# Moving TensorE's wait for the rounded identity from the head of its program to its first use

### What is the reference?

```python
def attention_layer(query, key_value, Wq, bq, Wk, bk, Wv, bv, Wo, bo, gamma, beta):
    Q = split_heads(query @ Wq.T + bq)
    K = split_heads(key_value @ Wk.T + bk)
    V = split_heads(key_value @ Wv.T + bv)
    scores = jnp.einsum('bhqd,bhkd->bhqk', Q, K) / np.sqrt(32)
    attn = jax.nn.softmax(scores, axis=-1)
    ctx = jnp.einsum('bhqk,bhkd->bhqd', attn, V)
    x = query + merge_heads(ctx) @ Wo.T + bo
    mu = jnp.mean(x, axis=-1, keepdims=True)
    var = jnp.mean(jnp.square(x - mu), axis=-1, keepdims=True)
    return (x - mu) / jnp.sqrt(var + 1e-5) * gamma + beta

x = attention_layer(x, ctx_1024, *layer0)
x = attention_layer(x, ctx_1024, *layer1)
```

### What was edited?

The wait for the rounded identity leaves the head of TensorE's program and goes into `turn_maxima`, in front of the first turn (first head group, first pair). Nothing else is moved. The first wait that TensorE then meets is that of `first_split` in the first V projection.

```diff
             def turn_maxima(v, pair):
 
+                if v == 0 and pair == 0:
+                    pe.wait_ge(ident_rounded, 1)
                 pe.wait_ge(max_done, v * (2 * GROUP) + 4 * (pair + 1))
                 for qt in range(2):
                     mm = nc.tensor.matmul(sc[0:2, qt, SPAN:SPAN + QH], row_max[0:QH, pair, qt, :], ident[0:QH, 0:QH],
...
-            pe.wait_ge(ident_rounded, 1)
             for it in items():
                 for g in range(UNITS):
                     u = it.i * UNITS + g
```

### What does the profiler show before the change?

How to read it: one execution, slowest core, us unless ns; L and a number is a source line. 1 busy time by engine, 2 the same in 40 slices (tenths; PEclk the granted TensorE clock), 3 DMA queues, 4 the chain that set the end, 5 groups by cost and what they waited for, 6 DMA issues and landing times. The chain is left out here.

```text
span 1498.6 us, 31386 instructions
## 1 busy us (share of the span) xinstructions
PE 1439.8 (96%) x10944; PEld 1377.9 (92%) x10944; DVE 969.9 (65%) x1457; ACT 1073.3 (72%) x2354; POOL 1054.8 (70%) x936
## 2 busy tenths in 40 slices
PE   5899999999999999999999999999999999999995
PEld 5799999999999999999999999999999999999983
DVE  3456675756657576676766657666575766757664
ACT  3577776777777777777777777777776777777763
POOL 2477776767768676777777778677786767777663
PEclk9799999999999999999999999999999999999998
DMA  6566656556556556566466575566556457456532
GB/s 167 94 133 117 141 111 130 109 103 155 104 124 133 102 126 124 126 143 153 108 139 151 125 143 128 88 145 105 125 111 123 106 103 156 96 120 131 103 64 56
DMA packets 141323, 180.65 MB, mean 121 GB/s; under 512 B 43240, under 2 KB 96616, under 8 KB 141168
## 3 DMA queue, kind: packets, MB, share of 16 engines
q1 hardware_dynamic: 141168, 178.64, 57.7%
HBM read 56.64 MB, written 11.24 MB: 45 GB/s over the span
## 5 line engine op out<-in xcount | busy, mean ns | idle before, releaser
L997 POOL TENSOR_TENSOR e_lo<-e_ring,e_hi 125x448 fp32r<-125x448 f32 x756 | 904.2, 1213 | 344.3 <-ACT e_ring L795 273.7
L864 DVE TENSOR_REDUCE row_max<-sc 112x1 fp32r<-112x752 f32 x512 | 480.2, 938 | 360.0 <-PE sc L627 358.3
L792 ACT ACTIVATE e_hi<-sc 125x448 fp32r<-125x448 f32 x768 | 420.8, 548 | 154.2 <-PE pv L662 92.1
L795 ACT ACTIVATE e_ring<-sc 125x448 f32<-125x448 f32 x768 | 424.8, 553 | 1.0 <-DVE e_lo L918 1.0
L661 PE MATMUL pv<-e_hi,v_sb 125*65 125x224 f32 x1536 | 352.2, 267 | 8.9 <-POOL e_lo L997 7.3
L662 PE MATMUL pv<-e_lo,v_sb 125*65 125x224 f32 x1536 | 350.1, 265 | 0.0
L646 PE MATMUL sc<-q_stack,k_stack 128*125 128x224 f32 x1536 | 281.6, 277 | 1.2 <-ACT e_ring L795 0.7
L646 PEld LDWEIGHTS sc<-q_stack,k_stack 128*125 128x125 f32 x1536 | 233.4, 188 | 7.4 <-ACT e_ring L795 5.1
L545 PE MATMUL proj<-w_hi,c_hi 128*125 128x256 f32 x768 | 221.3, 288 | 16.0 <-ACT ident L814 13.4
L661 PEld LDWEIGHTS pv<-e_hi,v_sb 125*65 125x65 f32 x1536 | 210.1, 137 | 15.4 <-issue 13.4
L662 PEld LDWEIGHTS pv<-e_lo,v_sb 125*65 125x65 f32 x1536 | 209.8, 137 | 8.0
(11 more groups left out here) (80 smaller groups left out, 2196.1 us busy)
## 6 DMA issues: line engine op xcount, KB each, us to landing
k_stack<-stage_hi SPq DMA_DIRECT2D x256, 187.5 KB, 4.4
k_stack<-stage_lo SPq DMA_DIRECT2D x128, 187.5 KB, 4.9
raw<-in_ctx_t SPq DMA_DIRECT2D x62, 375.0 KB, 3.6
q_stack<-stage_hi SPq DMA_DIRECT2D x256, 56.0 KB, 4.2
pv_wide<-pv_sb SPq DMA_DIRECT2D x128, 112.0 KB, 2.6
raw<-in_w_pieces SPq DMA_DIRECT2D x28, 256.0 KB, 3.2
q_stack<-stage_lo SPq DMA_DIRECT2D x128, 56.0 KB, 4.1
pv_wide<-inverse SPq DMA_DIRECT2D x64, 112.0 KB, 2.5
```

The lines of the kernel that those rows point to most:

```text
L792: nc.scalar.activation(e_hi[:, c % 4, :], src, ACT.Exp, scale=SCALE).then_inc(e_hi_act, 1)
L795: nc.scalar.activation(e_ring[0:KEYS, c % 3, :], src, ACT.Exp, scale=SCALE).then_inc(exp_done, 1)
L864: nc.vector.tensor_reduce(row_max[0:QH, j // 2, qt, j % 2:j % 2 + 1], sc[0:QH, 0:2, 0:SPAN], AX.XY, ALU.max).then_inc(max_done, 1)
L997: nc.gpsimd.tensor_tensor(e_lo[:, c % 4, :], e_ring[0:KEYS, c % 3, :], f32(e_hi[:, c % 4, :]), ALU.subtract).then_inc(e_lo_pool, 1)
```

### How fast was the old version?

| | |
|---|---|
| time, median of 3 | 1503.2 us (1501.63 to 1504.07) |
| the profiled execution | 1500.44 us, span 1498.6 us |
| granted clock, mean | 0.988 |
| TensorE matmul busy | 1439.8 us (96%) |
| TensorE weight load busy | 1377.9 us (92%) |
| ScalarE, GpSimd, VectorE busy | 1073.3 (72%), 1054.8 (70%), 969.9 us (65%) |

### Faster or slower?

About level: a run takes 0.3% less time than it did.

The changed kernel takes 1497.7 us (median of 19 runs, 1493.6 to 1503.9) against 1502.6 us before (19 runs on the same chip). The ratio is 0.997 with a 95% interval of 0.9959 to 0.9982, so 0.003 x 1502.6 = 4.5 us are gained, between 2.7 and 6.2. The profiled execution took 1497.14 us, span 1495.4 us.

The account below looks back on a forecast made before the run. TensorE was taken to bound the kernel in steady state, handing on time saved at the start. The first K projection at 14.4 instead of 18.63 gains 4.2 us, less 1.0 for the clock: 1503.2 - 3.2 = 1500.0 us, range 1496.8 to 1502.8.

Parts of the forecast that it names:

- clock term: First K projection: slow pace may last into it, 2.9 us at half pace costing 1.5 us; about two thirds, 1.0, taken off.
- the start is handed on to the end: Whole kernel: TensorE is busy 90% or more in steady state, so time saved at the start reaches the end.
- What bounds the next step: Before the first K projection: ScalarE rounds until 13.30, VectorE splits until 13.82, plus 0.57 eviction; start 14.4, 4.2 us gained.
- the fear: Head: early work in pieces with gaps may keep TensorE slow into the K projection, another 2.9 us at half pace.
- That the clock was the gain: Early-activity rival at the head: slow pace over sooner, first K near 14 to 15 us, most of 4.6 us; no chance given.
- The strongest way to the other side: Broken-up start leaves clock low until 30 us; some 9 us of matmuls double, 4.8 us slower, 1508.0; slower 0.08.

### Why was the prediction right, and its clock term was too large?

The forecast was 3.2 us faster than 1503.2, 1500.0 us in a range of 1496.8 to 1502.8; the kernel took 1497.7 us against 1502.6 and gained 4.5 us (2.7 to 6.2).

**The main cause.** The first V projection no longer stands behind ScalarE's whole head of splits and the identity at its end. It starts at 6.33 us instead of 13.36, overlaps with the splits and ends at 12.65 us, and so the first K projection starts at 14.04 us instead of 18.63. These 4.59 us are handed on through a kernel whose TensorE is busy 96% of the span; 4.5 us are measured at the end.

**That the start is handed on to the end** held in both directions. With TensorE's start pushed back by a further wait for the bias rows, the first K projection came 5.26 us later and the kernel took 4.2 us more (2.3 to 6.2). Times of single runs also move with the mean granted clock, by 0.90 us per 0.001; compared at equal clock by a fitted line, that kernel takes 4.8 us more (standard error 0.7), and the changed kernel, 4.59 us ahead at the first K projection, 4.2 us less (0.6, though its runs are from another session, in which the kernel before took 1.4 us more).

**What bounds the next step.** The prediction said that the gain is cut from 4.9 to 4.2 us, because ScalarE still rounds the identity until 13.30 us and VectorE splits until 13.82. So it came: TensorE waits 1.39 us for VectorE's eviction of V in front of the first K projection. The start was forecast at 14.4 and came at 14.04, since the last split ended 0.28 us earlier in that execution and VectorE's part of the eviction starts 0.07 us before that end; in an execution where the wait stood in front of the first K projection, ScalarE waited for the load of x, the last split ended at 14.18 us and the K projection started at 14.67. That kernel has the same ratio as the change, 0.997. TensorE's wait for the identity cost nothing there: it was rounded at 13.72 us. Which of the two engines sets the eviction is not shown: in the changed kernel VectorE's part starts right behind its last split, but also 0.48 us behind ScalarE's part, and in the kernel before, where it waited for ScalarE, that distance was 0.50.

**The clock, the step that was mis-sized.** The prediction took off 1.0 us for matmuls at half pace in the first K projection. In the profiled execution the change paid nothing: the half pace ended near 12.1 us, during the splits. Without this term the sum is 4.2 us, close to the measured 4.5. The half pace was real, though the granted-clock column reads 1.00 at the head: in the kernel before, matmuls of the same shape start 0.21 us apart until 16.3 us and 0.12 us apart behind it. Nor was the fear groundless: with the identity waited for in front of the last quarter of V, TensorE idled 1.94 us there, V's last quarter and the K projections ran at half pace until 19.9 us, and of a lead of 3.52 us 1.4 us were left at the 100th matmul. That kernel gained 2.3 us (0.5 to 4.1).

The Trainium skill, page "TensorE: Matmul & The Clock Gate", section "What's actually happening", states that the low clock is the default and activity releases it, and that the point of release varies from run to run. The traces agree: the same matmuls, issued without gaps, ran at half pace from 13.36 to 16.3 us in the kernel before and from 18.25 to 22.1 us where the start was pushed back; with the change, in pieces, from 6.33 to 12.1 us. With the wait in front of the first K projection, where TensorE does the same work up to there, the half pace ended near 10.2 us.

**That the clock was the gain** is ruled out at the head. In the kernel before with 42 matmuls on a buffer of ones put in front of the head's wait, V ran at full pace and the first K projection was only 1.04 us earlier (after 0.4 us that those matmuls held V up). At most about 1.5 of the 4.59 us could have come from the pace alone. That kernel still took 3.5 us less than the one before (0.5 to 6.5), and not by its head: the average of its mean clocks was 0.9927 against 0.9903, and in its trace a later stretch of low clock is missing. At equal clock it gains 1.1 us (standard error 0.8). Whether the early activity made that stretch rarer stays open. The change had no such help: the average of its clocks is 0.9895, not above that before.

**The strongest way to the other side**, a clock low until 30 us and 1508.0 us, did not come. A low stretch of 16.9 us came later, as in the kernel before with 16.5 us, and started with the same matmul. It costs 6.2 us (the lead of the execution without it grew by that much between 32 and 60 us) and cancels between the two, since both have it in the profiled executions. In the traces of the four variants it lasts 17.1 us once, some 10 us in two pieces twice, and is missing once; of the runs without a trace only the mean clocks are known, 0.9895 on average with the change, 0.9903 before. By the fitted 0.90 us per 0.001 this is 0.7 us against the change, within the errors. Why it came in some executions and not in another stays open.

### What carries over to other kernels?

A wait at the head of an engine's program holds back everything behind it, also what doesn't need it; put it in front of the first reader, then read the next bound from the trace before counting the whole early start: of 7.03 us at the first matmul, 4.59 were left after the eviction that ScalarE and VectorE set. Where one engine bounds the rest of the program, as TensorE does here, a shift of its first steps can reach the end in full: 4.59 us earlier gave 4.5 us less, 5.26 us later 4.2 us more, with errors of about 2 us. To see a gain of 0.3% under a scatter of the same size, compare the position of the same instruction in both traces early on, and the times at equal granted clock, where the change does not move the clock itself.

### What did the runs show of the hardware?

- Runs of one and the same kernel differ by up to 8 us (1497.3 to 1505.7, 32 runs), and much of it goes with the mean granted clock (0.995 to 0.987): 0.90 us per 0.001.
- In the changed kernel the clock fell to 0.50 in front of the second group's Q projection. In the 6.2 us before, TensorE was busy for 3.61 us and its longest idle time was 1.31 us. The clock stayed at 0.50 for 16.9 us in which TensorE was busy for 13.83.
- The granted-clock column reads 1.00 from 13.36 to 16.30 us in the kernel before, where 14 matmuls take 2.94 us (0.21 us each, 0.12 behind it). The half pace at the head of a trace is seen in the matmuls and not in this column.
- The same first matmuls, started at 6.33, 6.38 and 6.48 us in three executions, reached full pace near 12.1, 10.2 and 10.2 us.
- In one execution, that with the added early matmuls, the clock stayed at 1.00 from 20 to 60 us. The idle gaps in front of the scores were the same there (1.03 us twice), that in front of the Q projection was 0.55 us instead of 1.31. One execution doesn't show that this gap decides.
